# Expert stage of a four-layer token network: eight largest from the logits, masks on POOL, shares in diagonals, pooling by blocks

## What was changed

The maxima and the eight largest are taken from the logits in PSUM, one block at a time, and no longer from the exponentials. VectorE replaces the eight in the logits by a very low number. POOL makes the masked exponentials of blocks 0 and 1, VectorE those of 2 and 3. The shares' scale (one over the sum) sits in a diagonal matrix, made on POOL, with which TensorE turns the masked exponentials; on the way back it sits in the block-diagonal form. Turning and pooling alternate by block. The bias of the second expert product comes in by a product. The outputs are products over 64 rows in place of 128, the fillers ahead of them have 256 columns in place of 512, and all centring comes behind them. Of the lines taken out of the stage, which the kernel before shows, the diff has only the fillers.

```diff
+LOWEST = -3.0e38
+POOLED_PS, HID_PS, OUT_PS = 1, 2, 3
+WVO_ZERO, FILT_ZERO, RAW_ZERO = 1, 2, 3
...
-        moT = cut(E * B)
         moB = cut(4 * C).rearrange("p (j o) -> p j o", o=C)
         assert at[0] + 1024 <= XM_END - G * T
-        moD = cut(4 * 256).rearrange("p (j m o) -> p j m o", j=4, m=8)
+        moD = cut(4 * P).rearrange("p (j m o) -> p j m o", j=4, m=4)
+        moM = cut(16).rearrange("p (j m) -> p j m", j=4)
+        share_d = cut(4 * P).rearrange("p (j n) -> p j n", j=4)
...
+            def experts():
+                pool.wait_ge(S("ln_applied"), ln_at(7))
+                for par in range(2):
+                    link(pool.memset(pool_[64 * par + C:64 * par + C + 1, :, :], 1.0))
+                def mark(j):
+                    pool.wait_ge(S("moe_rep"), j + 1)
+                    link(pool.tensor_scalar(rep[:, j, :], rep[:, j, :], LOWEST, None, ALU.is_equal))
+                    link(pool.tensor_tensor(pm[:, j, :], rep[:, j, :], ex[:, j, :], ALU.mult))
+                    pool.sem_inc(S("pm_a"), 1)
+                def diagonal(j):
+                    pool.wait_ge(S("moe_sum"), j // 2 + 1)
+                    link(pool.tensor_scalar(share_d[:, j, :], ident, mo[:, 8 + j:9 + j], None, ALU.mult))
+                    pool.sem_inc(S("share_d"), 1)
+                mark(0)
+                diagonal(0)
+                mark(1)
+                for j in range(1, 4):
+                    diagonal(j)
+            experts()
...
-                    for j in (2, 3):
-                        pe.wait_ge(S("x_moe"), j + 1)
+                    for j in range(CH):
+                        pe.wait_ge(S("x_moe"), j // 2 * 2 + 2)
                         centre_images(pe, k, j)
...
                 for j in range(4):
                     for gg in range(2):
...
+                        last = full(bank[64 * gg:64 * gg + 64, 4 + j, 0:T], gwc, xmQ[:, 2 * j + gg, :])
+                    last.then_inc(S("gate_l"), 1)
                 for g in range(G):
                     for h in range(2):
...
+                        last = pe.transpose(bank[:, g // 2, (2 * (g % 2) + h) * P:(2 * (g % 2) + h + 1) * P],
                                             xmQ[:, g, h * P:(h + 1) * P], ident)
...
+                    if g % 2:
                         last.then_inc(S("xtok_ps"), 1)
-                keep_busy(BUSY_EXPERTS[0], 7)
...
+                pe.wait_ge(S("xtok_a"), 1)
+                keep_busy(BUSY_EXPERTS[0], 0)
+                def turn_shares(j):
+                    pe.wait_ge(S("pm_a" if j < 2 else "pm_b"), j % 2 + 1)
+                    pe.wait_ge(S("share_d"), j + 1)
+                    if j == 3:
+                        pe.wait_ge(S("pmt_a"), 1)
+                    for h in range(2):
+                        to = bank[:, 4 if (j, h) == (3, 1) else 4 + j, T + h * P:T + (h + 1) * P]
+                        last = full(to, pm[:, j, h * P:(h + 1) * P], share_d[:, j, :])
                     last.then_inc(S("pmt_ps"), 1)
...
-                    keep_busy(BUSY_EXPERTS[1] * half, 3)
...
+                def pool_tokens(j):
+                    if j == 3:
+                        pe.wait_ge(S("xtok_b"), 1)
+                        pe.wait_ge(S("pmt_b"), 1)
+                        pe.wait_ge(S("pmt_a"), 4)
+                    else:
+                        pe.wait_ge(S("xtok_a"), j + 1)
+                        pe.wait_ge(S("pmt_a"), j + 1)
+                    for g in (2 * j, 2 * j + 1):
                         for h in range(2):
                             last = mm(bank[:, 0, g * 64:(g + 1) * 64], xtok[:, g, h, :],
...
-                keep_busy(BUSY_EXPERTS[2], 3)
+                                      pmt[:, j, h, 64 * (g % 2):64 * (g % 2) + 64], start=(h == 0), stop=(h == 1))
+                    return last
+                for j in range(4):
+                    turn_shares(j)
+                    if j:
+                        pool_tokens(j - 1)
+                pool_tokens(3).then_inc(S("expert_ps"), 1)
+                mm(bank[0:C, 1, :], ident[0:C, 0:C], w2b.rearrange("p (o e) -> p o e", o=1).to_broadcast([C, B, E]),
+                   start=True, stop=False, skip_group_check=True)
                 pe.wait_ge(S("pooled"), 2)
                 pe.wait_ge(S("w_moe"), 48)
                 for e in range(E):
                     half = slice(64 * (e % 2), 64 * (e % 2) + C + 1)
                     last = full(bank[:, 2 + e % 2, e // 2 * B:(e // 2 + 1) * B], w1[half, e // 2, :],
                                 pool_[half, e // 2, :])
...
+                last.then_inc(S("expert_ps"), 1)
                 pe.wait_ge(S("hid"), 1)
                 for e in range(E):
...
-                keep_busy(BUSY_EXPERTS[3], 3)
...
+                    last = mm(bank[0:C, 1, e:E * B:E], w2[:, e, :], hid[:, e % 2, e // 2, :],
+                              start=False, stop=(e == E - 1), skip_group_check=True)
+                last.then_inc(S("expert_ps"), 1)
+                keep_busy(BUSY_EXPERTS[3], 3, 2 * P)
+                for half in range(2):
+                    pe.wait_ge(S("eo_bd"), half + 1)
+                    for g in range(4 * half, 4 * half + 4):
+                        rows = slice(64 * (g % 2), 64 * (g % 2) + 64)
+                        last = full(bank[:, 4 + 2 * half + g % 2, g // 2 % 2 * T:(g // 2 % 2 + 1) * T],
+                                    moD[rows, g // 2, :, :], pm[rows, g // 2, :])
...
             def expert_exp(j):
...
+                act.wait_ge(S("moe_max"), j + 1)
+                act.activation(ex[:, j, :], bank[:, 4 + j, 0:T], ACT.Exp,
                                bias=mo[:, 52 + j:53 + j], accum_out=mo[:, 4 + j:5 + j]).then_inc(S("moe_exp"), 1)
...
+            def expert_tokens(j):
+                act.wait_ge(S("xtok_ps"), j + 1)
+                act.activation(xtok[:, 2 * j:2 * j + 2].rearrange("p g h n -> p (g h n)"), bank[:, j, :], ACT.Copy)\
+                    .then_inc(S("xtok_a"), 1)
+            def expert_pmt(j, h=2):
+                act.wait_ge(S("pmt_ps"), j + 1)
+                act.activation(pmt[:, j, 0:h, :].rearrange("p h n -> p (h n)"), bank[:, 4 + j, T:T + h * P], ACT.Copy)\
+                    .then_inc(S("pmt_a"), 1)
             expert_exp(0)
+            expert_tokens(0)
             expert_exp(1)
...
+            expert_tokens(1)
             expert_exp(2)
...
             expert_exp(3)
...
+            expert_tokens(2)
+            expert_pmt(0)
+            expert_pmt(1)
+            expert_pmt(2)
+            expert_pmt(3, 1)
             act.preload_act_table_set("gelu_and_others")
...
+            act.wait_ge(S("expert_ps"), POOLED_PS)
             for q in range(2):
                 for par in range(2):
                     last = act.activation(pooled_to(q, par), pooled_of(q, par), ACT.Copy)
             last.then_inc(S("pooled"), 1)
...
+            act.wait_ge(S("expert_ps"), HID_PS)
             act.activation(hid.rearrange("p two e b -> p two (e b)"), bank[:, 2:4, 0:E // 2 * B], ACT.Gelu)\
                 .then_inc(S("hid"), 1)
...
+                def top(j):
+                    return mo[:, 16 + 8 * j:24 + 8 * j]
+                def expert_max(j):
+                    dve.wait_ge(S("gate_l"), j + 1)
+                    link(dve.max(top(j), bank[:, 4 + j, 0:T]))
+                    dve.scalar_tensor_tensor(out=mo[:, 52 + j:53 + j], in0=gb, scalar=mo[:, 16 + 8 * j:17 + 8 * j], in1=gb,
+                                             op0=ALU.subtract, op1=ALU.subtract).then_inc(S("moe_max"), 1)
+                def expert_mark(j):
                     dve.wait_ge(S("moe_exp"), j + 1)
...
+                    dve.match_replace(out=rep[:, j, :], in_to_replace=top(j), in_values=bank[:, 4 + j, 0:T],
+                                      imm_value=LOWEST).then_inc(S("moe_rep"), 1)
+                def expert_sums(half):
+                    dve.wait_ge(S("moe_exp"), 2 * half + 2)
+                    dve.reciprocal(mo[:, 8 + 2 * half:10 + 2 * half], mo[:, 4 + 2 * half:6 + 2 * half])\
+                        .then_inc(S("moe_sum"), 1)
+                expert_max(0)
+                expert_max(1)
+                expert_max(2)
+                expert_mark(0)
+                expert_max(3)
+                expert_mark(1)
+                expert_sums(0)
+                expert_mark(2)
+                expert_mark(3)
+                expert_sums(1)
+                for j in (2, 3):
+                    dve.wait_ge(S("moe_rep"), j + 1)
+                    dve.scalar_tensor_tensor(out=pm[:, j, :], in0=rep[:, j, :], scalar=LOWEST, in1=ex[:, j, :],
+                                             op0=ALU.is_equal, op1=ALU.mult).then_inc(S("pm_b"), 1)
+                dve.wait_ge(S("xtok_ps"), 4)
+                dve.tensor_copy(xtok[:, 6:8].rearrange("p g h n -> p (g h n)"), bank[:, 3, :]).then_inc(S("xtok_b"), 1)
+                dve.wait_ge(S("pmt_ps"), 4)
```

(91 more changed lines are left out.)

## What the kernel has to compute

```python
def _L2_ffn_ref(x, gate_w, gate_b, weight1, weight2):
    logits = einsum('bsd,ed->bse', x, gate_w) + gate_b
    probs = softmax(logits, axis=1)                       # over the tokens
    vals, idx = top_k(probs.transpose(0, 2, 1), 8)
    topv, topi = vals.transpose(0, 2, 1), idx.transpose(0, 2, 1)
    gathered = take_along_axis(x, topi.reshape(Bn, 8 * 16)[:, :, None], axis=1)
    pooled = einsum('bked,bke->bed', gathered.reshape(Bn, 8, 16, Dn), topv)
    h = gelu(einsum('ebd,edh->ebh', concat([pooled, 1]), weight1), approximate=False)
    out = einsum('ebh,eho->ebo', concat([h, 1]), weight2)
    weighted = out * topv          # for each chosen token
    outputs = zeros.at[batch, topi].add(weighted)
t = t + _L2_ffn_ref(_ln_t(t), ...)
x = x + _L3_conv_ref(_ln_c(x), ...)   # a scan over 16 rows comes next
```

## The kernel as it stood

| what | value |
|---|---|
| time, median of 3 runs | 374.2 us (373.46 to 378.72) |
| the profiled execution's own time | 377.58 us |
| its span in the trace | 373.7 us |
| mean granted TensorE clock | 0.98 |
| PE busy (matmuls) | 338.3 us, 91% of the span, 4044 instructions |
| DVE busy | 229.0 us, 61%, 461 instructions |
| ACT busy | 191.1 us, 51%, 415 instructions |
| POOL busy | 68.3 us, 18%, 70 instructions |
| chain that ended last, by engine | PE 63%, DVE 14%, ACT 10%, issue 5%, DMA 4% |

### Profiler output for the unedited kernel

One profiled execution on the slowest core, in us unless ns is written; L12 is line 12 of the kernel. 1 busy time (PEld: TensorE's weight loads), 2 busy tenths in 40 slices (PEclk: granted clock), 3 DMA queues, 4 the chain that ended last, 5 costly groups with the idle time before them and its releaser, 6 DMA issues.

```text
span 373.7 us, 9497 instructions
## 1 busy us (share of the span) xinstructions
PE 338.3 (91%) x4044; PEld 222.2 (59%) x4044; DVE 229.0 (61%) x461; ACT 191.1 (51%) x415; POOL 68.3 (18%) x70
## 2 busy tenths in 40 slices
PE   8969999999998989898889898999998899999990
PEld 2445665566646879566545387357655554763790
DVE  5679768789849422347668555544446375245894
ACT  2988688988868300044953465530356225033560
POOL 4027788876530001000000000000000000000000
PEclk9999999999999999899999999899999899999997
DMA  8960000000061000020000000000000000000004
GB/s 240 120 195 3 2 4 2 2 5 2 3 141 31 2 5 2 4 59 2 2 0 2 0 3 0 3 0 2 2 0 2 0 3 0 2 2 1 0 2 115
DMA packets 7570, 8.95 MB, mean 24 GB/s; under 512 B 3856, under 2 KB 6816, under 8 KB 7200
## 3 DMA queue, kind: packets, MB, share of 16 engines
q1 hardware_dynamic: 5862, 7.28, 9.1%
q10 hardware_dynamic: 1664, 1.05, 0.9%
HBM read 5.70 MB, written 1.05 MB: 18 GB/s over the span
## 4 chain that ended last, share of the span: by engine, by line
PE 63%; DVE 14%; ACT 10%; issue 5%; DMA 4%; SPq 2%; DVEq 0%; ACTq 0%
PE bank L681 28%; PE bank L1116 6%; PE bank L281 5%; PE bank L275 5%; DMA arena<-in_w_spec 4%; PE bank L1043 4%; PE bank L1054 3%; PE bank L882 2%; PE bank L906 2%; ACT lnv L380 2%; SPq L565 1%; ACT rs L385 1%; DVE arena L1814 1%; PE bank L795 1%; PE bank L1173 1%
## 5 line engine op out<-in xcount | busy, mean ns | idle before, releaser
L374 ACT ACTIVATE sq<-bank 128x512 f32<-128x512 f32 x33 | 19.5, 593 | 64.8 <-PE bank L275 49.6
L681 PE MATMUL bank<-xn,sb_w_attn 128*128 128x512 f32 x64 | 34.5, 621 | 3.6 <-DVE attn_scratch L1575 1.8
L681 PE MATMUL bank<-sb_consts 128*128 128x512 f32 (+1 forms) x80 | 36.0, 562 | 0.0
L666 POOL MEMSET arena<- 128x128 f32 x4 | 0.8, 206 | 192.1 <-DVE xQ L1860 132.6
L281 PE MATMUL bank<-sq,sb_consts 128*128 128x512 f32 x66 | 35.0, 616 | 0.5 <-ACT sq L374 0.3
L380 ACT ACTIVATE lnv<-bank 128x512 f32<-128x512 f32 x33 | 19.7, 597 | 30.6 <-PE bank L281 30.4
L625 POOL COPY arena<-arena 64x512 f32<-64x512 f32 (+1 forms) x32 | 32.8, 1100 | 5.5 <-ACT arena L1285 4.6
L1116 PEld LDWEIGHTS bank<-arena,sb_w_late 128*128 128x128 f32 x180 | 23.0, 190 | 10.9 <-DVE arena L1872 8.0
L681 PE MATMUL bank<-arena 64*32 64x256 f32 (+4 forms) x466 | 26.0, 379 | 2.6 <-ACT arena L1285 1.3
L1116 PE MATMUL bank<-arena,sb_w_late 128*128 128x128 f32 (+1 forms) x180 | 26.4, 283 | 1.5 <-DVE arena L1872 0.3
L617 POOL TENSOR_TENSOR attn_scratch<-attn_scratch 128x512 f32<-128x512 f32 x16 | 20.4, 1274 | 33.7 <-DVE attn_scratch L1585 33.7
(11 more groups left out here) (209 smaller groups left out, 659.7 us busy)
## 6 DMA issues: line engine op xcount, KB each, us to landing
sb_w_late<-in_w_late SPq DMA_DIRECT2D x1, 1100.5 KB, 18.1
arena<-in_w_spec SPq DMA_DIRECT2D x4, 256.0 KB
arena<-arena SPq DMA_DIRECT2D x4, 256.0 KB, 4.2
arena<-fourier SPq DMA_DIRECT2D x1, 768.0 KB, 15.9
sb_w_attn<-in_w_attn SPq DMA_DIRECT2D x1, 641.0 KB, 7.6
xR<-in_x ACTq DMA_DIRECT2D x4, 128.0 KB, 3.3
xR<-in_x SPq DMA_DIRECT2D x4, 128.0 KB, 3.9
arena<-arena SPq DMA_DIRECT2D x4, 128.0 KB, 2.3
```

The lines of the kernel that those rows point to most:

```text
L374: act.activation(sq[:, i % 2, :], bank[:, centre_bank(i), :], ACT.Square).then_inc(S("ln_squared"), 1)
L681: return mm(ps, lhsT, rhs, start=True, stop=True)
```

## Measured

Slower: a run takes 0.77% more time than it did.

| what | before | after |
|---|---|---|
| time, median of 20 runs | 376.2 us (373.5 to 378.7) | 378.7 us (377.8 to 381.5) |
| ratio after to before | | 1.0077, 95% interval 1.0055 to 1.0099 |
| the profiled execution's own time | 377.58 us | 379.56 us |
| its span in the trace | 373.7 us | 377.7 us |
| span, median over several executions | 372.4 us (28, timed beside the experiments; 370.9 to 375.0) | 376.9 us (20; 375.9 to 379.7) |

The kernel became slower by 0.77%, about 2.9 us by the means (the medians differ by 2.5 us); 372.2 us had been forecast. (The 374.2 us that the forecast started from was the median of three runs; twenty give 376.2 us.) The span, the part of an execution that its trace covers, grew by 4.5 us: the time outside it became about 1.8 us shorter and hides that much of the loss.

The account below looks back on a forecast made before the run. The prediction took the expert stage as one chain on TensorE, other engines only opening its next step: 374.2 + 0.3 (up to pooled tokens) - 2.3 (narrower fillers) = 372.2 us, range 370.0 to 375.0.

Parts of the forecast that it names:

- POOL's chain: Before pooling: two masks (1.3 to 1.9 us each) and four diagonals on POOL, ending 3.9 to 5.0 us after about 279.1 us.
- From there TensorE has 5.5 us to do: After POOL's masks and diagonals: three turnings at 0.5 us, four pooling quarters at 1.0 us; pooling ends +0.3 us.
- The named risk: Pooling: TensorE, idle while POOL masks the second block, gets half clock; adds some 4 us, giving 376 us; slower 0.03.
- the bias product: Second expert product: replaces fillers that lay under the copies; no time of its own in the sum.
- The narrower fillers: Ahead of the outputs: six passes taking 4.53 us, mostly at half clock, take about half with 256 columns: -2.3 us.
- Outputs and centring: 0: End of the expert stage: as many passes as before, and the new order is off the path: 0 us.

## Afterwards

### Why the prediction was wrong

Forecast was 372.2 us, 2.0 us less than before, with 376 us named as the way in which it could end on the slow side. Measured: 378.7 against 376.2 us, a ratio of 1.0077. Of the 6.5 us between 372.2 and 378.7 us, 2.0 come from the starting value (374.2 us, the median of three executions) and 4.5 from the change itself, which added 2.5 us to the medians where it was to save 2.0. Below, the stage is the expert stage, from its first logits product on TensorE to ScalarE's first square of the next layer norm; it took 29.2 us before and 35.2 and 33.6 us in two traces after. Fillers are products whose result nobody reads, a filler of 512 columns being two passes (matmul instructions) of 512 columns.

The main cause of the slowdown is TensorE's clock. Masking the second block on POOL leaves TensorE idle for 2.28 us. The granted clock then goes to 0.5 (1.2 GHz of 2.4) and stays there for 20 us in one trace and 17 us in a second, through pooling, both expert products and the fillers. With two fillers of 512 columns put into that idle time, and nothing else altered, the clock held through the pooling, the stage took 29.2 us in place of 35.2 and 33.6, and the kernel took 0.9927 of the time before in place of 1.0077.

The Trainium skill, page "TensorE: Matmul & The Clock Gate", section "What's actually happening", says that the throttled state is the default and that activity releases it. These traces agree: stretches without a change of the clock show 0.50 or 1.00 only, and in all eight traces fillers of 256 or 512 columns stood ahead of each rise in this stage.

Point by point:

- **POOL's chain was forecast too short, by about one microsecond beyond the upper bound.** The forecast had POOL begin 2.9 us into the stage and TensorE turn the second block of masked shares at 6.8 to 7.9 us; it was 3.15 and 8.8 us. The masks took 1.68 and 1.95 us from the start of the compare to the end of the product (1.3 to 1.9 forecast). The gaps between POOL's instructions and the hand-over to TensorE, 0.97 us in all beside 4.68 us of work, were left out. With fillers holding the clock this is what remains of the step: the pooling done 1.46 us later than before, against 0.3 forecast. Moved to VectorE, a mask is one fused instruction of 0.37 us in place of POOL's two, which makes it over four times as fast. The Trainium skill, page "GPSIMD Engine Reference", section "Key points", has VectorE at about twice POOL's pace for elementwise work. Instruction against instruction these traces have two to three times: 0.72 to 1.14 us on POOL, 0.37 us on VectorE.
- **"From there TensorE has 5.5 us to do" is the step that failed.** The forecast counted three turnings of shares and the pooling at full clock. They took 9.0 us after, from the turning of the second block to the end of the pooling. With fillers ahead of the wait the same passes took 5.0 us. The count of passes was right and their clock wrong. The pooling ended 17.8 us into the stage in that trace, 12.4 us before: of the 5.5 us between them, 4.0 are thus the clock and 1.5 POOL's chain.
- **The named risk was right in kind and too small.** It had the clock at half for the pooling alone, at 4 us, and the pooling did lose 4.0 us. It did not say what would bring the clock back. The change had taken out the filler of 512 columns in the middle of the pooling and the one behind it, and behind the pooling stood only the bias product, two passes of 512 columns over 32 rows and not 128, and passes of 32 columns. Half clock ran on, and the way from the end of the pooling to the end of the expert products took 8.0 us, 2.8 us more than before; with all masks on VectorE, at full clock through the first product, it took 5.4 us. The forecast had taken the bias product for a full replacement of the filler and put the loss at nothing. With fillers in the idle time alone this part still took 6.5 us against 5.2 before, as the clock fell in the first expert product; no run put the taken-out fillers back.
- **The narrower fillers gave 1.5 us, not 2.3.** They ran almost wholly at half clock (2.86 us until the outputs), where before the clock came back near their end (4.36 us). This was a term of the right kind, mis-sized.
- **"Outputs and centring: 0" gave 0.8 us.** In the kernels with the masks on VectorE and with the fillers in the idle time, it was 1.3 to 1.4 us. Sixteen output passes over 64 rows took 2.00 us there, sixteen over 128 rows 3.88 us before; the forecast counted passes and not rows.

A rival was that the narrow passes alone cost the clock, with or without idle time. It does not hold for the pooling: with all masks on VectorE, turning and pooling are just as narrow and ran at full clock with the idle time gone (0.9886 of the time before, stage 25.5 us). The traces bear it out for how long the clock stays down. With the wide fillers behind the idle time, the clock fell there in one of two traced executions and came back after 3 us, not 17 to 20, though it fell once more, for some 7 us, among the 32-column passes of the first expert product; that kernel took 1.0023 of the time before. The Trainium skill, page "TensorE: Matmul & The Clock Gate", section "A second HAM failure mode: psum-queue depth-cycling", tells of a kernel in which short idle times between groups of matmuls were enough to let the clock go back and forth. The kernel before without its first two fillers shows that here: idle times of 0.85, 0.94 and 0.78 us among narrow passes, and half clock for about 7 us.

The whole time understates all this. Time less span was 3.4 to 4.0 us in each of 28 executions of the kernel before and 1.7 to 1.9 us in each of 52 of all the other kernels. So the stage lost 6.0 and 4.4 us in the traces and the median span 4.5 us (372.4 to 376.9 us), but the whole time only 2.9 us (2.1 to 3.7). Likewise the kernel with fillers in the idle time took 2.7 us less than before by its ratio, while its stage is as long as before and its median span only 0.7 us shorter. And the kernel before without its first two fillers, whose ratio of 1.0019 looks like no loss, has a span 2.2 us longer (median 374.9 against 372.7 us).

What stays open: why the time outside the span is 1.8 us shorter in every kernel but the one before. It is so with nothing but its two first fillers taken out of that kernel, so neither the new expert stage nor the merged clears are needed for it. That the clock once held across the same 2.27 us of idle time, with fillers behind it, was seen and not explained. And in both kernels in which the clock held through the pooling without that idle time, wide fillers also ran closer ahead of the pooling; no run parts the two.

### What to carry to other kernels

When work moves to a slower engine, price the wait that it gives TensorE twice: once for its length, and once for the clock of everything behind it up to the next wide products. In this kernel fillers belonged inside the wait, ahead of the semaphore (0.9927 of the time before) and not behind it (1.0023), and with only narrow work behind it a clock that had fallen stayed down for 17 to 20 us. The change was worth having once its two masks went back to VectorE: 1.1% faster than before in place of 0.8% slower, and 3.1 us shorter in the span. And compare spans as well as whole times: here 1.8 us outside the span hid two fifths of a loss of 4.5 us.

### What the runs showed of the hardware

- Product passes whose contraction has 64 rows, taken from the upper and the lower half of the partitions in turn, ran two at a time: sixteen of 256 columns took 2.00 us, where sixteen of 128 rows took 3.88 us (2.75 and 1.13, centring between them). The lines of the kernel with the masks on VectorE and of before, from their PE timelines:

```profile
294.32 2.00 PE L700 MATMUL bank<-arena 64*128 64x256 f32 x16
```

```profile
298.13 2.75 PE L681 MATMUL bank<-arena 128*128 128x256 f32 x12
...
301.84 1.13 PE L681 MATMUL bank<-arena 128*128 128x256 f32 x4
```

  The Trainium skill, page "TensorEngine Tiling (Array Packing)", section "Theoretical Speedup", gives up to twice the pace for a dimension of 64 or less. The 1.94 here agrees.
- On POOL the same compare of 128x256 took 0.87 us the first time and 1.14 us the second, with VectorE busy beside it in both; a 128x128 product with a column took 0.61 us. Why the second was slower was not tried.
- An idle time of 2.3 us was followed by half clock in three of four executions: both of the changed kernel, and one of two with fillers behind it.
